# Mixed-expert tiles: 16 tiles that hold the rests of two experts each, then 64 tiles of one expert, in place of 95 tiles of one expert

## What was changed

The rests (count modulo 128) of experts 2c and 2c+1 share mixed tile c, the even expert's from the front and the odd one's from the back; where they do not fit, the odd expert's rest gets a tile of its own among the 64. A mixed tile c always belongs to chunk c, so its weights have fixed addresses. In it both large experts are computed on all 128 rows, the hidden values are multiplied on VectorE by a weight that is zero on the other expert's rows, and both down products are added in PSUM with the small one. The low halves of the small weights are made by VectorE for chunks 0 to 3 and by GpSimd, one ahead of each gather, for 4 to 15; ScalarE makes the last 6 high halves inside the loop. Ahead of the loop, ScalarE takes over `scale_xa` and the first one-hot row from VectorE, the last `weigh` is put between the tile one-hots, small loads are issued on ScalarE's queue, the spare rows are stored earlier, and VectorE's loop is unrolled instead of a hardware loop. Tile and hidden transposes have one PSUM bank each instead of two, which frees a bank pair for the mixed tiles.

```diff
...
+    MIX_HID = 2 * INTER + CINTER
     RANK = cond_rank
     ADAPTERS = P // RANK
 
-    TILES = (TOKENS * TOP_K + EXPERTS * (P - 1)) // P
-    ITERS = -(-TILES // UNROLL)
+    MIXED = CHUNKS
+    PURE = TOKENS * TOP_K // P
+    TILES = MIXED + PURE
...
+    VECTOR_LOWS = 4
+
+    POOL_HOTS = TOP_K - 1
...
+        tile_bank, hidden_bank = bank[0], bank[4]
+        small_bank, large_bank, down_bank = [bank[1], bank[5]], bank[2:4], bank[6:8]
...
+            sp.wait_ge(spare_rows_made, 3)
+            for v in range(UNROLL):
+                rows = h_dram[TOKENS + v * P:TOKENS + (v + 1) * P, :]
+                sp.dma_start(rows[:, 0:D + EXPERTS], spare_zeros[:, :]).then_inc(spare_rows_stored, 16)
+                sp.dma_start(rows[:, D + EXPERTS:], spare_index[:, v, :]).then_inc(spare_rows_stored, 16)
...
-            for c in range(POOL_SPLITS):
+            def make_low(c):
                 pool.wait_ge(w_high_made, c + 1)
                 pool.tensor_tensor(w_low[:, c], w_small_up[:, c], w_high[:, c].bitcast(F32), ALU.subtract)\
                     .then_inc(low_by_pool, 1)
-
...
+                if VECTOR_LOWS + t < CHUNKS:
+                    make_low(VECTOR_LOWS + t)
...
+            def make_row_hots(g):
+
+                act.wait_ge(rows_placed, g + 1)
+                for b in range(g * UNROLL, (g + 1) * UNROLL):
+                    nc.scalar.activation(square[:, b % 2, :], iota_row[:, :], ACT.Square, scale=-1.0,
+                                         bias=slot_row[:, b, 0:1]).then_inc(squared, 1)
+                    act.wait_ge(squared, b + 1)
+                    nc.scalar.activation(row_hot[:, b, 0, :], square[:, b % 2, :], ACT.Relu,
+                                         scale=token_minus[:, b:b + 1], bias=token_value[:, b:b + 1])\
+                        .then_inc(scalar_row_hots, 1)
...
+                if g + 1 < GROUPS:
+                    scale_xa(g + 1)
...
+                if t < MIXED:
+                    both = large_bank[j][:, 0:4 * INTER].rearrange("p (e h i) -> p e h i", e=2, h=2)
+                    nc.scalar.activation(silu_g[:, j, 0:2 * INTER].rearrange("p (e i) -> p e i", e=2),
+                                         both[:, :, 0, :], ACT.Silu)
+                    ins = nc.scalar.activation(silu_g[:, j, 2 * INTER:], small_bank[j][:, 0:CINTER], ACT.Silu)
+                else:
+                    ins = nc.scalar.activation(silu_g[:, j, 0:HID], large_bank[j][:, 0:HID], ACT.Silu)
+                ins.then_inc(silu_ready, 1)
...
+                if SPLIT_FIRST + t < CHUNKS:
+                    if t == 0:
+
+                        act.wait_ge(masks_ready, 1)
+                    make_high(SPLIT_FIRST + t)
...
-                dve.wait_ge(rows_placed, g + 1)
-                for j in range(UNROLL):
-                    b = bass.ds(g * UNROLL + j, 1)
-                    for k in range(TOP_K - POOL_HOTS):
-                        ins = dve.tensor_scalar(row_hot[:, b, k, :].rearrange("p o t -> p (o t)"), iota_half[:, :],
-                                                slot_row[:, b, k:k + 1].rearrange("p o k -> p (o k)"),
-                                                token_value[:, b], ALU.is_equal, ALU.mult)
-                    ins.then_inc(vector_row_hots, 1)
...
                 route(g)
                 place(g)
-                weigh(g)
-
+                if g + 1 < GROUPS:
...
+            chain(dve.tensor_tensor(counts_int[:, 0, :], counts, expert_sign[:, :], ALU.mult))
+            dve.tensor_scalar(counts_int[:, 1, :], counts_int[:, 0, :], 7, None, ALU.arith_shift_right)
+            chain(dve.tensor_scalar(counts_int[:, 2, :], counts_int[:, 0, :], P - 1, None, ALU.bitwise_and))
+            chain(dve.tensor_copy(full_rest[:, :, :], counts_int[:, 1:3, :]))
+
+            chain(dve.scalar_tensor_tensor(rest_over[:, :], even(rest), float(-P), odd(rest), ALU.add, ALU.add))
+            chain(dve.tensor_scalar(apart[:, :], rest_over[:, :], 0.0, None, ALU.is_gt))
+            chain(dve.tensor_tensor(odd(full), odd(full), apart[:, :], ALU.add))
...
+            chain(dve.tensor_tensor(key[:, :, :], key[:, :, :], over_b(key_base[:, :]), ALU.add))
+
+            chain(dve.tensor_tensor(moved[:, :, :], key[:, :, :], over_b(limit[:, :]), ALU.is_ge))
+            chain(dve.tensor_tensor(moved[:, :, :], moved[:, :, :], over_b(shift[:, :]), ALU.mult))
+            chain(dve.tensor_tensor(key[:, :, :], key[:, :, :], moved[:, :, :], ALU.add))
...
+            for b in range(2 * RING):
+                make_tile_hot(b)
+            weigh(GROUPS - 1)
+            for b in range(2 * RING, BLOCKS):
+                make_tile_hot(b)
...
+            dve.tensor_scalar(rows_of[:, :, 0], even(rest), part_index[:, 0:1], None, ALU.is_gt)
+            dve.tensor_scalar(index_of[:, :, 0], even(rest), part_index[:, 0:1], None, ALU.is_gt)
+            dve.tensor_scalar(index_of[:, :, 1], even(rest), part_index[:, 0:1], None, ALU.is_le)
+            chain(dve.scalar_tensor_tensor(rest_odd[:, :], apart[:, :], 0.0, odd(rest), ALU.is_equal, ALU.mult))
+            dve.tensor_scalar(rows_of[:, :, 1], rest_odd[:, :], part_left[:, 0:1], None, ALU.is_ge)\
+                .then_inc(masks_ready, 1)
...
-            for c in range(POOL_SPLITS, SPLIT_FIRST):
-                make_low(c)
...
-            for c in range(SPLIT_FIRST, CHUNKS):
+            for c in range(VECTOR_LOWS):
                 make_low(c)
...
+            def weigh_mixed(t):
+                j, row = t % 2, h_tile[:, t % H_RING, :]
+                dve.wait_ge(gathered[t % H_RING], 16 * (t // H_RING + 1))
+                dve.tensor_tensor(mixed_weight[:, j, 0:2], row[:, D + 2 * t:D + 2 * t + 2], rows_of[:, t, :], ALU.mult)
+                index = D + EXPERTS + 2 * t
+                dve.tensor_tensor(mixed_index[:, j, :], row[:, index:index + 2], index_of[:, t, :], ALU.mult)\
+                    .then_inc(mixed_step, 1)
+                dve.wait_ge(mixed_step, 2 * t + 1)
+                if t >= UNROLL:
+
+                    dve.wait_ge(scattered[t % UNROLL], 16 * (t // UNROLL))
+                dve.tensor_tensor(scatter_index[:, t % UNROLL:t % UNROLL + 1], mixed_index[:, j, 0:1],
+                                  mixed_index[:, j, 1:2], ALU.add).then_inc(mixed_indexed, 1)
+                dve.tensor_tensor(mixed_weight[:, j, 2:3], mixed_weight[:, j, 0:1], mixed_weight[:, j, 1:2], ALU.add)\
+                    .then_inc(mixed_step, 1)
+                dve.wait_ge(mixed_step, 2 * t + 2)
+
+            def multiply(t):
+                j = t % 2
+                if t < MIXED:
+                    weigh_mixed(t)
                 dve.wait_ge(silu_ready, t + 1)
-                if not first:
+                if t >= 2:
 
                     dve.wait_ge(hiddenT_ready, t - 1)
-                dve.tensor_tensor(hidden[:, j % 2, :], silu_g[:, j % 2, :], bank[2 + j % 2][:, HID:2 * HID],
-                                  ALU.mult).then_inc(hidden_ready, 1)
-
-            def copy_hiddenT(t, j, first=False):
+                if t < MIXED:
+                    both = large_bank[j][:, 0:4 * INTER].rearrange("p (e h i) -> p e h i", e=2, h=2)
+                    for n in range(2):
+                        run = slice(n * INTER, (n + 1) * INTER)
+                        dve.scalar_tensor_tensor(hidden[:, j, run], silu_g[:, j, run], mixed_weight[:, j, n:n + 1],
+                                                 both[:, n, 1, :], ALU.mult, ALU.mult)
+                    ins = dve.scalar_tensor_tensor(hidden[:, j, 2 * INTER:], silu_g[:, j, 2 * INTER:],
+                                                   mixed_weight[:, j, 2:3], small_bank[j][:, CINTER:2 * CINTER],
+                                                   ALU.mult, ALU.mult)
+                else:
+                    ins = dve.tensor_tensor(hidden[:, j, 0:HID], silu_g[:, j, 0:HID], large_bank[j][:, HID:2 * HID],
+                                            ALU.mult)
+                ins.then_inc(hidden_ready, 1)
...
+                larges = 2 if t < MIXED else 1
+                dve.tensor_copy(hiddenT[0:INTER, j, 0:larges, :],
+                                hidden_bank[0:INTER, 0:larges * P].rearrange("p (n t) -> p n t", n=larges))
+                dve.tensor_copy(hiddenT[:, j, larges, :], hidden_bank[:, larges * P:(larges + 1) * P])\
+                    .then_inc(hiddenT_copied, 1)
...
+                if t < MIXED:
+                    pe.matmul(large_bank[j][:, 0:4 * INTER].rearrange("p (e r) -> p e r", e=2), tileT[:, j, c, :],
+                              w_large_up[:, 2 * t:2 * t + 2, c, :], start=c == 0, stop=c == KC - 1,
+                              skip_group_check=True)
+                    if c == 0:
+                        if t < VECTOR_LOWS:
+                            pe.wait_ge(low_by_vector, t + 1)
+                        else:
+                            pe.wait_ge(low_by_pool, t - VECTOR_LOWS + 1)
```

(185 more changed lines are left out.)

250 lines of the change are left out of this document (126 added, 124 removed).

## The program it belongs to

```python
w, sel = _routing(x, gate_w)                    # top 4 of 32, softmax weights renormalised
cw_large = zeros((T, 32)).at[rows, sel].add(w)
cw_small = zeros((T, 16)).at[rows, sel // 2].add(w)
large = _moe(x, Wg, Wu, Wd, cw_large)           # silu(x Wg) * (x Wu) * cw, then Wd; inner width 96
small = _moe(x, cWg, cWu, cWd, cw_small)        # the same with 16 experts, inner width 128
return x_in + large + 0.05 * small              # x is the dense layer's output, x_in its input
```

## Where the time went without the edit

| | kernel before |
|---|---|
| time, median of 3 | 383.78 us |
| the profiled execution | 383.92 us, span 382.1 us, mean granted TensorE clock 0.896 |
| busy PE / PEld / DVE / ACT / POOL | 311.0 / 276.9 / 232.5 / 144.8 / 242.6 us |
| tables written (`gather_table`, L751) | at 88.1 us |
| loop on PE, from the first tile transpose to the last down | 91.9 to 349.5 us |
| last scatter, read back, sum, store | 349.5 to 382.1 us |
| GpSimd per tile: gather issue, scatter issue | 973 ns, 1017 ns, about 0.3 and 0.4 us of issue idle ahead of them |
| `scale_xa` and first one-hot row on VectorE, per group | 0.60 and 1.04 us |
| 12 one-hot rows of a group on GpSimd | 9.7 to 12.4 us; the last end at 74.6 us |
| `w_large_down` load | issued at 66.9 us, 16.8 us to landing |

### Its profile

One profiled execution on the slowest core, in us unless ns is written; L12 is line 12 of the kernel. 1 busy time (PEld: TensorE's weight loads), 2 busy tenths in 40 slices (PEclk: granted clock), 3 DMA queues, 4 the chain that ended last, 5 costly groups with the idle time before them and its releaser, 6 DMA issues.

```text
span 382.1 us, 7706 instructions
## 1 busy us (share of the span) xinstructions
PE 311.0 (81%) x1951; PEld 276.9 (72%) x1951; DVE 232.5 (61%) x732; ACT 144.8 (38%) x431; POOL 242.6 (63%) x266
## 2 busy tenths in 40 slices
PE   3999840553999999999999999999999999995000
PEld 1454540332999999999999999999999999993000
DVE  2159888997455555565555555556555555552595
ACT  1133321704444444444544444444444444442000
POOL 2008889975377777777777777677777777763000
PEclk9999965555899999999999999999999999998555
DMA  7964777972244455333433334333333333331998
GB/s 274 444 220 130 248 265 260 252 182 71 65 143 150 148 176 165 109 111 109 124 105 113 112 107 121 94 115 109 117 109 119 109 109 112 111 104 56 326 415 357
DMA packets 22369, 62.70 MB, mean 164 GB/s; under 512 B 5408, under 2 KB 10272, under 8 KB 22112
## 3 DMA queue, kind: packets, MB, share of 16 engines
q1 hardware_dynamic: 13216, 34.26, 26.3%
q0 software_dynamic: 9120, 28.03, 23.7%
HBM read 44.44 MB, written 17.83 MB: 163 GB/s over the span
## 4 chain that ended last, share of the span: by engine, by line
PE 74%; DVE 14%; DMA 6%; issue 2%; SPq 2%; POOL 0%; DVEq 0%; ACT 0%; POOLq 0%; ACTq 0%
PE bank L959 18%; PE bank L947 16%; PE bank L979 11%; PE bank L981 11%; PE bank L931 6%; DMA y_back<-y_rows 4%; PE bank L968 3%; PE bank L969 3%; DVE tile_hot L713 2%; PE bank L841 2%; PE bank L829 2%; SPq L337 2%; DVE row_hot L669 1%; DVE x_back L815 1%; PE bank L849 1%
## 5 line engine op out<-in xcount | busy, mean ns | idle before, releaser
L395 POOL DMA_INDIRECT y_rows<-y_sb,scatter_index x95 | 96.6, 1017 | 44.0 <-issue 30.0
L388 POOL DMA_INDIRECT h_tile<-h_rows,gather_table x95 | 92.4, 973 | 35.1 <-issue 18.3
L947 PE MATMUL bank<-w_large_up,tileT 128*128 x380 | 93.9, 329 | 0.0
L959 PE MATMUL bank<-w_high,tileT_high 128*128 x190 | 79.5, 418 | 0.0
L477 ACT ACTIVATE tileT_high<-tileT 128x256 fp32r<-128x256 f32 x95 | 39.6, 417 | 103.0 <-DVE tileT L768 103.0
L947 PEld LDWEIGHTS bank<-w_large_up,tileT 128*128 128x128 f32 x380 | 64.9, 192 | 5.2
L760 DVE TENSOR_TENSOR tileT_low<-tileT,tileT_high 128x256 fp32r<-128x256 f32 x95 | 40.4, 425 | 45.9 <-ACT tileT_high L477 45.9
L784 DVE COPY hiddenT<-bank 96x128 f32<-96x128 f32 x95 | 27.3, 287 | 60.9 <-PE bank L969 60.9
L383 POOL TENSOR_SCALAR row_hot<-iota_half,slot_row,token_value 128x128 f16<-128x128 f16 x48 | 41.8, 882 | 29.5 <-DVE slot_row L662 29.5
L501 ACT ACTIVATE y_sb<-bank,h_tile 128x256 f32<-128x256 f32 x95 | 45.0, 474 | 35.9 <-PE bank L981 35.9
L979 PE MATMUL bank<-w_large_down,hiddenT 96*128 x190 | 56.8, 379 | 0.7 <-DVE hiddenT L785 0.7
(11 more groups left out here) (125 smaller groups left out, 407.4 us busy)
## 6 DMA issues: line engine op xcount, KB each, us to landing
y_back<-y_rows SPq DMA_DIRECT2D x16, 512.0 KB, 10.1
w_large_up<-large_up SPq DMA_DIRECT2D x16, 384.0 KB, 5.3
w_small_up<-small_up SPq DMA_DIRECT2D x1, 4096.0 KB, 15.1
w_large_down<-large_down SPq DMA_DIRECT2D x1, 3072.0 KB, 16.8
h_rows<-h_sb SPq DMA_DIRECT2D x16, 160.0 KB, 1.9
xT<-x_blocks SPq DMA_DIRECT2D x4, 512.0 KB, 4.7
w_small_down<-small_down SPq DMA_DIRECT2D x16, 128.0 KB, 5.1
x_back<-x_rows SPq DMA_DIRECT2D x4, 512.0 KB, 4.5
```

The costliest lines, as they stand in the source:

```text
L388: pool.indirect_dma_start(h_tile[:, t % H_RING, :], None, h_dram[:, :], bass.IndirectOffsetOnAxis(gather_table[:, t:t + 1].bitcast(U32), 0))\
L395: pool.indirect_dma_start(y_dram[:, :], bass.IndirectOffsetOnAxis(scatter_index[:, j:j + 1].bitcast(U32), 0), y_sb[:, j, :], None).then_in ...
L947: pe.matmul(halves[:, :, 0:INTER], tileT[:, j, c, :], w_large_up[:, bass.ds(e, 1), c, :].rearrange("p o (h i) -> p (o h) i", h=2), start=c ...
L959: last = pe.matmul(halves[:, :, INTER:HID], rows[:, j, part, :], w[:, bass.ds(chunk, 1), part, :].rearrange("p o (h i) -> p (o h) i", h=2) ...
```

## Measured

New time over old: 0.9629, so faster.

The changed kernel takes 368.46 us (median of four, 367.87 to 370.35) against 383.5 us (median of four): ratio 0.9629, 95% interval 0.9604 to 0.9653, so it is 3.7% faster (the two medians alone, 15.0 us apart, would give 3.9%). Its profiled execution, the fastest of the four, has a span of 365.7 us, 16.4 us less than the profiled one before.

A forecast was written before the change was run, and what follows sets the result against it. The prediction took TensorE to bound the loop at 2.67 us per plain tile. Fifteen fewer tiles (-40), dearer mixed tiles (+26) and an earlier start (-8) sum to -22 us, so 362 us, range 353 to 374.

The forecast's parts named there:

- Fifteen tiles fewer: Loop bounded by TensorE: each tile removed saves one 2.67 us period, 15 x 2.67 = 40.0 us less.
- A mixed tile: TensorE in the loop: wider up products, one more down product and transpose add 1.2 us, 3.9 us in all.
- VectorE's round: Ring VectorE, TensorE's transposes, VectorE in a mixed tile: 3.7 to 3.9 us, level with TensorE.
- A mixed tile beside a low half: GpSimd's low half, gather and scatter need 4.2 us; 4.3 us taken per mixed tile, 16 x 1.6 = 26 us back.
- The start of the loop: Ahead of the loop: work leaving VectorE and GpSimd's low halves moving away, less new key arithmetic, bring 8 us.
- this load as a limit: Ahead of the loop: the later last store holds back the large down weights, limiting the gain; no separate size.
- The sum: Whole kernel: -40 + 26 - 8 = -22 us, so 362 us; the read back at the end stays.
- The way to slower: Mixed tiles: GpSimd and VectorE disturb each other, about 6.8 us each, 66 us back, about 402 us; chance of slower 0.04.

## Review

### Why the direction and the loop's length were nearly right and the start was wrong

**The measured outcome.** The change takes 15 tiles of 2.67 us out of a loop that TensorE fills, 40.0 us. With 80 plain tiles in place of 95 and nothing else changed (it leaves out the slots beyond), the old kernel's loop shrank by 40.2 us in one execution. The 16 mixed tiles give 24.0 us of that back: the changed loop is only 16.2 us shorter (255.9 to 239.7 us). Nothing else moved the end: the tail stayed at 32.5 us, and the loop started at 93.5 us as before, because TensorE waited until 91.7 us for the load of `w_large_down`, with the tables ready 15.2 us earlier. That makes 16.4 us between the profiled spans, and 15.0 us between the medians, 368.46 for 383.5 us.

**Fifteen tiles fewer, forecast 15 x 2.67 = 40 us: right.** In a loop without gaps on its chain, a unit of work costs one period, and the period of a plain tile was 2.67 us before and after.

**A mixed tile, forecast to cost TensorE 1.2 us more than a plain one, 3.9 us in all: right.** It took 3.85 us wherever nothing disturbed it. VectorE's round beside it was forecast level with that, 3.7 to 3.9 us; without low halves TensorE had no gap in 44.0 us, so it bounded the tile, not VectorE. The extra is two up products of double width (0.65 us), a down product (0.43 us) and a transpose (0.11 us), read off the chain's pieces.

**A mixed tile beside a low half, forecast 4.3 us because GpSimd alone needs 4.2 us for a low half, a gather and a scatter: the number near, the mechanism another.** While low halves are made, a mixed tile takes 4.16 us; over all 16 the excess over plain tiles was 24.0 us for 26 forecast. With all low halves made ahead of the loop every mixed tile took 3.85 us, and the kernel 4.1 us less (ratio to the old kernel 0.9514 instead of 0.9629). But GpSimd's own rate did not set 4.16 us. The forecast took 1.53 us per low half from a stretch of the old kernel in which VectorE's one-hots ran beside it; in the loop one takes 1.28 to 1.31 us. Where GpSimd goes from one scatter to the next without waiting for another engine, the distance is 3.85 us, and ahead of every second scatter it waits about 1.0 us for `y_sb`, which ScalarE writes from TensorE's down product. What holds the tile up is that a low half delays one operation of VectorE. That the forecast came within 2 us is partly luck: it also charged 4.3 us to all 16 tiles, where 11 low halves are made inside the loop. Of the 24.0 us, 16 x 1.18 = 18.9 us are the mixed tiles' own work and 3.7 us went with the low halves; the last 1.4 us were not taken apart.

What the low halves do is seen in the timeline of the changed kernel, one mixed tile:

```profile
128.35 1.00 POOL L417 DMA_INDIRECT y_rows<-y_sb,scatter_index  x1 [1.03 <-ACT y_sb L566]
...
128.88 0.41 DVE L868 COPY tileT<-bank 128x256 f32<-128x256 f32 x1
...
129.37 1.28 POOL L424 TENSOR_TENSOR w_low<-w_small_up,w_high 128x512 fp32r<-128x512 f32 x1
...
129.78 1.17 DVE L860 TENSOR_TENSOR tileT_low<-tileT,tileT_high 128x256 fp32r<-128x256 f32 x1 [0.48 <-ACT tileT_high L537]
...
131.84 0.34 DVE L902 SCALAR_TENSOR_TENSOR hidden<-silu_g,mixed_weight,bank 128x128 f32<-128x128 f32 x1
...
132.21 1.00 POOL L417 DMA_INDIRECT y_rows<-y_sb,scatter_index  x1 [0.42 <-issue]
132.24 0.42 PE L1116 MATMUL bank<-identity,hidden 128*96 128x128 f32 x2 [0.42 <-DVE hidden L902]
```

`tileT_low` takes 0.42 us when GpSimd computes nothing, and 1.17 us here. It ends at 130.95 us, 0.30 us after GpSimd's subtraction ended at 130.65. At 104.87 and 121.44 us it ends 0.30 and 0.29 us after GpSimd's, and at 134.24 us, where only 0.28 us of GpSimd's were left, it took 0.58 us and again ended 0.30 us after it. So it is held until GpSimd is done, not slowed in proportion. VectorE's pass, 2.02 us for a plain tile and 3.09 us for a mixed one without low halves, here runs from 128.35 to 132.18 us, 3.83 us, and TensorE then waits 0.42 us for `hidden`. In the next tile most of GpSimd's subtraction falls beside the copy of the tile, and the delay is small. So the starts of VectorE's passes are by turns 4.46 and 3.87 us apart (128.35, 132.81, 136.68 us), 4.16 us on average. The Trainium skill, page "SBUF — State Buffer", section "Who interferes with whom", says that a VectorE instruction with two inputs in SBUF and a GpSimd instruction that reads SBUF contend for one shared read port, and that the one issued second blocks until the first is done. The trace agrees for this pair of subtractions. The copy of a tile from PSUM, with no input in SBUF, kept its 0.41 us beside a GpSimd subtraction (133.35 us, with GpSimd's from 133.23 to 134.52).

**The start of the loop, forecast 8 us earlier: the step that failed.** The gain up to the tables was there, more than forecast: they were written 11.8 us earlier (76.5 us for 88.3). The largest part is in the last eight tile one-hots, which ran beside GpSimd's low halves in the old kernel (first line) and have GpSimd idle beside them now (second line):

```profile
74.42 10.25 DVE L713 TENSOR_TENSOR tile_hot<-iota_half,slot_tile 128x384 f16<-128x384 f16 x8 [0.52 <-PE bank L918]
```

```profile
71.33 3.30 DVE L812 TENSOR_TENSOR tile_hot<-iota_half,slot_tile 128x320 f16<-128x320 f16 x8
```

The first eight, with no low half beside them, took 4.02 us in the old kernel and 3.40 us in the new one. None of the 11.8 us reached the loop. TensorE also waits for the last weights, and their load was issued at 73.6 us instead of 66.9 and landed after 18.1 us, at 91.7. SyncE issues its transfers in order; the load stands behind four stores of token rows, and these wait for the routing weights of the last group, which the change computes after eight tile one-hots, up to 71.4 us. The chain of waits of the changed kernel shows that path:

```profile
70.92 0.29 DVE h_sb L698
71.21 0.21 DVE h_sb L701
71.48 0.33 SPq L326
...
73.24 0.32 SPq L326
73.61 18.08 DMA w_large_down<-large_down
```

Two runs show it to be the cause. With the last `weigh` computed right after the last `place` again, the load was issued at 62.0 us and the kernel took 357.48 us. With the load put ahead of the four stores, it was issued at 56.0 us and the kernel took 358.06 us. On the scale of those runs the changed kernel takes 368.7 us, and the loop started 10.5 and 9.6 us earlier than in it, more than the 8 us forecast. The forecast had named this load as a limit but charged it too little: it needed the issue time and the 16.8 us of the old profile added up, and that sum set against the time of the first transposed tile. Before the change that sum was 66.9 + 16.8 = 83.7 us, hidden behind tables written at 88.3 us. The change moved the two towards each other from both sides, by 11.8 and by 6.7 us, and its landing came another 1.3 us later. The program also waits for this load ahead of the first tile transpose, although the first product that reads `w_large_down` comes at 100.7 us, 7.2 us after the first up product; the wait moved to that product was not tried.

**The sum.** Forecast -40 + 26 - 8 = -22 us; measured -40.2 + 24.0 - 0.1 = -16.3 us in the profiled executions. The forecast of 362 us is 6.5 us below the measured 368.5. The start makes up 7.9 us of that and the mixed tiles 2.0 us the other way, by the profiles; the rest is that the profiled spans differ by 1.4 us more than the medians.

**The way to slower, a mixed tile of 6.8 us: did not come.** It supposed that GpSimd's low halves double every operation of VectorE in a mixed tile. In the timeline of the mixed tiles the copies that ran beside a low half kept their time and only the subtraction with both inputs in SBUF was held; the product and the small operations ran behind it and took what they take without low halves. The period grew from 3.85 to 4.16 us, by 0.3 us and not by 2.9.

### What to carry to other kernels

When a change brings one input of a join (a step that waits for several results) forward, list the others with their landing times (issue plus duration) before taking the gain: here 11.8 us of table work were won and a load of 18 us behind an in-order queue took them all. Moving a small computation out of the critical chain can be dear if stores wait for it and a large load stands behind those stores: 2 us of VectorE work held back 3 MB by 11.7 us and saved 0.8 us. Padding that costs whole periods of the bounding engine is worth removing even at 1.2 to 1.5 us more per merged tile, as long as the period of the merged tile is read from its own pieces.

### What the runs showed of the hardware

GpSimd holds one operation of VectorE until its own is done: a float32 subtraction of two SBUF tiles took 0.42 us alone and 0.55 to 1.18 us beside GpSimd's, and in all eleven cases it ended 0.29 to 0.30 us after it. The 3 MB load into 96 partitions took 16.7 to 20.0 us in all six kernels. Even in its last stretch in the changed kernel, from 88.0 to 91.7 us with no transfer issued since the last gather at 84.9 us, the DMA engines moved 173 GB/s, while the read back at the end of the kernel before moved 326 to 415 GB/s in its slices; why this load is so much slower was not tried. The granted clock of TensorE stood at 0.50 (1.2 GHz) through the wait for that load, and the first mixed tile ran part of its products at that level: 0.81 us became 1.49 us for an up product. The wait alone does not explain it: with the load put ahead of the stores the clock stood at 0.50 ahead of the loop as well and the first up product took the same 1.49 us, and in the kernel before it took 0.85 us for 0.49.
